# Scaling gathered embedding rows: from one VectorE multiplication per group to one ScalarE activation per tile

## The chip, the core and the metric

The kernel runs on one core of a Trainium2 chip. The metric is device time in microseconds of one launch. A core has TensorE (PE in the profile: matmuls, with PEld for its weight loads), VectorE (DVE), ScalarE (ACT), GpSimd (POOL) and SyncE (SP); they run their own instruction queues and wait for each other on semaphores.

## The reference

A recommendation tower for 2048 samples. Each sample picks one row of 64 numbers from each of 26 tables; with a dense vector they go through a layer-normalised interaction block and a small MLP. Cut to what matters:

```python
e = stack([tbl_n[ids[:, n]] for n in range(26)], axis=1)            # 2048 x 26 x 64, gathered
x = layer_norm(dense @ Wd.T, gd, bd)                                # 2048 x 128
y = layer_norm(einsum('bnd,ed->bne', e, Ws), gs, bs)                # each row: 64 -> 128, normalised
y = einsum('bne,pn->bep', y, Wsi)                                   # 26 rows -> 32
y = layer_norm(y, gsi, bsi)
T = concat([x[:, None], swapaxes(y, 1, 2)], axis=1)                 # 33 x 128 per sample
Z = einsum('bnd,bmd->bnm', T, T)[:, tril]                           # 528 products
z = layer_norm(Z @ Wl.T, gl, bl) * (arange(512) < 384)
h = relu(concat([z, dense], axis=1) @ W_top1 + b_top1)
y = relu(h @ W_top2 + b_top2) @ W_top3
```

The first normalisation divides each gathered row's projection by its standard deviation. The kernel works out that deviation from the row alone (a quadratic form with the matrix `gram`) and multiplies the 64 numbers of the row by its reciprocal before the projection.

## The kernel before

The batch is cut into 16 blocks of 128 samples; a block's 128 x 26 rows are 26 tiles of 128 rows, one row per partition, 64 numbers wide. The tiles of a block fall into four groups, of 8, 6, 6 and 6 tiles (`GROUPS`). A unit is 32 samples; four units make a block, and unit u needs the groups up to its own number. Each engine's body is a loop over slots, one slot per unit (64 in all, u = 0 to 63; s is the slot's number within a pass of 8 slots). The order of work in every queue is written out by hand. The first two and the last two passes are unrolled; the four between them are a loop of two turns.

GpSimd does nothing but gather: 416 indirect DMAs, one per tile, into two buffers `rows[0]` and `rows[1]` (L447). Before it refills the buffer of group q - 8, it waits for `rows_scaled` of that group (L444).

What the other engines do for group q and unit u in a slot:

- TensorE: `y_mm(u)` (projection, into `y_ps`), `transposes(u+2)` (waits for the gathered group), `u_mm(u+1)` (the first sum over 26 rows, reads `rows_n`, waits for `rows_scaled`), a piece of the MLP head for an earlier block, `gram_mm(u+2)`, another head piece, `z_mm(u)`.
- ScalarE: `row_std_f(u+1)` (square root of the rows' variances, L733), an early head piece (`head_early`: `o_square` in slots 0 and 4, `z_put` in 1 and 5, `h1_act`, `yo_copy` and `packed_high_f` in 2 and 6), `z_copy(u-1)` (L762), `put_x(u)` (L744), `y_square(u)` (L750, reads `y_ps`), `turn_copy(u+2)` (L727), `u_copy(u+1)` (L739), `y_std_f(u)` (L756), a late head piece.
- VectorE: `scale_rows(u+1)` (`row_inv`, L923, then `rows_n`, L926), an early head piece, `y_reduce(u)` (L933), `normalise(u)` (`y_inv` L937, `items` L940), `gram_reduce(u+2)` (`prod` L914, `row_var` L917).

The statistics of a group are ready one slot before its rows are used: row_var(u+1) comes at the end of slot u-1, row_std and row_inv at the beginning of slot u, the scaled rows right after, and `u_mm(u+1)` reads them in slot u. `row_std`, `row_inv`, `rows_n` and `y_sq` are single buffers. In passes 0 and 1 `prepare_slot` adds the preparation of the weights to slots 0 to 7 at the end of each engine's slot (two reductions for `wl_mean` on VectorE in slot 0, L987, for example).

Of the kernel before, what the change touches and what calls it, by code (L numbers as in the profile page):

```python
# [9 lines left out]
D_SPARSE = 64  # L10
# [9 lines left out]
P = 128  # L20
# [9 lines left out]
GROUPS = [(0, 8), (8, 14), (14, 20), (20, 26)]  # L30
# [41 lines left out]
def build_program(nc, table, ids, dense, size_c, base_c, eye, mask13, sel_p, sel_q,  # L72
# [5 lines left out]
    ALU = mybir.AluOpType  # L78
    ACT = mybir.ActivationFunctionType
    AX = mybir.AxisListType.X  # L80

    with ExitStack() as ctx:
        def sb(name, shape, dt=fp32):
            return ctx.enter_context(nc.sbuf_tensor(name, shape, dt))
# [4 lines left out]
        def sem(name):  # L89
            return ctx.enter_context(nc.semaphore(name))  # L90
# [7 lines left out]
        rows = [sb(f"rows{h}", [P, TILES, D_SPARSE]) for h in range(2)]  # L98
        rows_n = sb("rows_n", [P, TILES, D_SPARSE])
# [4 lines left out]
        row_inv = sb("row_inv", [P, 8])  # L104
# [134 lines left out]
        row_invd = sem("row_invd")  # L239
        rows_scaled = sem("rows_scaled")  # L240
        u_done = sem("u_done")
# [30 lines left out]
        def wait(eng, s, value):  # L272

            if not isinstance(value, int) or value > 0:
                eng.wait_ge(s, value)
# [13 lines left out]
        def at_end(i):  # L289
            return isinstance(i, int) and i == PASSES - 1  # L290

        def at_start(i):
            return isinstance(i, int) and i == 0
# [10 lines left out]
        def prepares(i):  # L304
            return isinstance(i, int) and i < 2
# [23 lines left out]
        def head_slots(i, per_slot, s):  # L329

            for back, step in per_slot.get(s % BLK_SLOTS, ()):
                o = s // BLK_SLOTS - back
                if not isinstance(i, int) or 0 <= 2 * i + o < BLOCKS:
                    step(i, o)
# [387 lines left out]
        def _(act):  # L722
# [6 lines left out]
            def row_std_f(q, v):  # L729
                n = GROUPS[v][1] - GROUPS[v][0]  # L730
                act.wait_ge(gram_sum, q + 1)
                wait(act, row_invd, q)
                nc.scalar.activation(row_std[:, 0:n], row_var[:, 0:n], ACT.Sqrt, bias=eps_sb[:],  # L733
                                     scale=1.0 / E_DIM).then_inc(row_stdd, 1)

            def u_copy_f(u, par):
                act.wait_ge(u_done, u + 1)
                wait(act, y_done, u - 1)
                nc.scalar.activation(u_sb[par][:], u_ps[:], ACT.Copy).then_inc(u_copied, 1)  # L739

            def put_x(u, par, i, h, v):
                wait(act, z_done, u - 1)
                src = x_t[:, bass.ds(i * BODY, BODY)].rearrange("p (j h v g) -> p h v j g", j=4, h=2, v=4)[:, h, v]
                nc.scalar.activation(items[par][:, :, 0].rearrange("p (j g) -> p j g", j=4), src,  # L744
                                     ACT.Copy).then_inc(x_put, 1)
# [13 lines left out]
            def z_copy(u, o, s):  # L759

                act.wait_ge(z_done, u + 1)
                nc.scalar.activation(  # L762
                    pairs[o][:, :, s * GSLOTS:(s + 1) * GSLOTS].rearrange("p q g -> p g q"),
                    z_ps[:, 0:GSLOTS * ITEMS].rearrange("p (g q) -> p g q", q=ITEMS),
                    ACT.Copy).then_inc(pairs_done, 1)
# [73 lines left out]
            def body(i, par):  # L839
                for s in range(SLOTS):  # L840
                    u = 8 * i + s
                    if not (at_end(i) and s == SLOTS - 1):
                        row_std_f(u + 1, (s + 1) % 4)
                    head_slots(i, head_early, s)
                    if prepares(i) and u - 1 in x_slots:
                        x_std_f(x_slots[u - 1])
                    if not (at_start(i) and s == 0):
                        z_copy(u - 1, (s - 1) // BLK_SLOTS % 2, (s - 1) % BLK_SLOTS)
                    put_x(u, s % 2, i, s // 4, s % 4)
                    y_square(u)  # L850
                    if not (at_end(i) and s >= 6):
                        turn_copy(u + 2, (s + 2) % 4)
                    if not (at_end(i) and s == SLOTS - 1):
                        u_copy_f(u + 1, 1 - s % 2)
                    y_std_f(u)
                    head_slots(i, head_late, s)
                    if prepares(i):
                        prepare_slot(u)
# [9 lines left out]
            def x_std_f(c):  # L868
                act.wait_ge(x_summed, c + 1)
                wait(act, x_invd, c)  # L870
                nc.scalar.activation(x_std[:], x_var[:], ACT.Sqrt, bias=eps_sb[:],
                                     scale=1.0 / E_DIM).then_inc(x_stdd, 1)

            def x_copy(c):
                act.wait_ge(x_turned, c + 1)
                nc.scalar.activation(x_t[:, c * X_CHUNK:(c + 1) * X_CHUNK], x_back, ACT.Identity, bias=bd_sb[:],
                                     scale=gd_sb[:]).then_inc(x_done, 1)
# [14 lines left out]
            x_std_f(0)  # L892
            turn_copy(0, 0)
            row_std_f(0, 0)
            x_copy(0)
            turn_copy(1, 1)
            u_copy_f(0, 0)
# [8 lines left out]
        def _(dve):  # L906
            V = nc.vector
# [8 lines left out]
                dve.wait_ge(gram_prod, q + 1)  # L916
                V.tensor_reduce(out=row_var[:, 0:n], in_=pr, axis=AX, op=ALU.add).then_inc(gram_sum, 1)  # L917

            def scale_rows(q, k_par, v):
                lo, hi = GROUPS[v]  # L920
                n = hi - lo
                dve.wait_ge(row_stdd, q + 1)
                V.reciprocal(row_inv[:, 0:n], row_std[:, 0:n]).then_inc(row_invd, 1)  # L923
                dve.wait_ge(row_invd, q + 1)
                wait(dve, u_done, q - (2 if v < 3 else 3))
                V.tensor_tensor(rows_n[:, lo:hi, :], rows[k_par][:, lo:hi, :],  # L926
                                row_inv[:, 0:n].unsqueeze(2).to_broadcast([P, n, D_SPARSE]),
                                ALU.mult).then_inc(rows_scaled, 1)

            def y_reduce(u):  # L930
                dve.wait_ge(y_squared, u + 1)
# [90 lines left out]
            def body(i, par):  # L1022
                for s in range(SLOTS):
                    u = 8 * i + s
                    if not (at_end(i) and s == SLOTS - 1):
                        scale_rows(u + 1, (s + 1) // 4 % 2, (s + 1) % 4)
                    head_slots(i, head_early, s)
                    if prepares(i) and u - 1 in x_slots:
                        x_norm(x_slots[u - 1])
                    y_reduce(u)  # L1030
                    normalise(u, s % 2)
                    if not (at_end(i) and s >= 6):
                        gram_reduce(u + 2, (s + 2) // 4 % 2, (s + 2) % 4)
                    head_slots(i, head_late, s)
                    if prepares(i):
                        prepare_slot(u)
# [93 lines left out]


            gram_reduce(0, 0, 0)
            scale_rows(0, 0, 0)
            gram_reduce(1, 0, 1)

            passes(dve, body)
# [90 lines left out]
```

## Time and profile before

| | |
|---|---|
| median of 3 runs | 586.7 us |
| the runs | 582.47, 587.01, 586.7 us |
| the profiled execution | 584.21 us |
| its span on the core | 582.4 us |
| mean granted TensorE clock | 0.977 |
| instructions | 18192 |

The span is what the profile covers; the 1.8 us between it and the time of the same execution lie around it. In the profile, "busy" is the time in which at least one instruction of the engine ran; an instruction's duration is longer than the step from its start to the next start where the next one is taken up before it has ended. Idle time before an instruction is put down to what released it.

### The profile page before, as it was taken

What the parts mean: (1) busy time and instruction counts of PE and PEld (TensorE: products, weight loads), DVE (VectorE), ACT (ScalarE), POOL (GpSimd) and SP (SyncE); (2) the same over time, 40 slices, a digit from 0 to 9 for tenths busy, and PEclk for the clock granted to TensorE, in tenths of its full rate; (3) what the DMA queues carried; (4) which work ended last, traced back from release to release, by engine and by line L of the source; (5) the groups of instructions that cost most, each with busy time, mean ns of one, the idle gap of its engine ahead of it and who ended that gap; (6) DMA issues with size and microseconds to landing.
All of it is one profiled execution on the core that took longest, in us unless ns stands there. A gap on an engine that the chain in (4) does not pass through costs nothing.

```text
span 582.4 us, 18192 instructions
## 1 busy us (share of the span) xinstructions
PE 517.6 (89%) x7515; PEld 400.3 (69%) x7515; DVE 358.8 (62%) x583; ACT 300.2 (52%) x704; POOL 402.3 (69%) x420
## 2 busy tenths in 40 slices
PE   1687998999897999998879999988997979989987
PEld 0564576687776777766658777766776768767776
DVE  6657658776664666656545676757665664756610
ACT  1346644656455564555334656555465554556542
POOL 5777777777777777777777777777777777775000
PEclk9999969999999999999898999999999998999999
DMA  8521241323222141413122131413222231413020
GB/s 224 171 64 27 65 97 24 82 42 87 37 76 52 27 99 28 97 27 98 27 70 57 30 96 29 98 27 89 38 71 55 64 61 28 96 30 87 6 71 1
DMA packets 51750, 37.23 MB, mean 64 GB/s; under 512 B 32530, under 2 KB 41554, under 8 KB 51410
## 3 DMA queue, kind: packets, MB, share of 16 engines
q1 hardware_dynamic: 38066, 22.38, 13.9%
q0 software_dynamic: 13312, 13.66, 12.1%
q8 instruction: 61, 1.00, 0.7%
q14 instruction: 23, 0.18, 0.1%
q10 hardware_dynamic: 288, 0.01, 0.0%
HBM read 27.09 MB, written 8.92 MB: 62 GB/s over the span
## 4 chain that ended last, share of the span: by engine, by line
POOL 66%; issue 21%; PE 8%; DVE 2%; ACT 1%; DMA 1%; POOLq 0%; ACTq 0%; DVEq 0%
POOL rows L447 66%; PE head_ps L565 2%; DMA rows<-in_table,idx_all 1%; PE u_ps L499 1%; PE head_ps L599 1%; PE head_ps L654 1%; DMA base_sb<-in_base_c 0%; PE z_ps L527 0%; PE head_ps L621 0%; ACT head_mem L828 0%; PE head_ps L540 0%; PE head_ps L543 0%; PE head_ps L539 0%; PE head_ps L606 0%; PE y_ps L516 0%
## 5 line engine op out<-in xcount | busy, mean ns | idle before, releaser
L447 POOL DMA_INDIRECT rows<-in_table,idx_all x416 | 402.1, 967 | 131.5 <-issue 126.2
L933 DVE TENSOR_REDUCE y_sum<-y_sq 128x32 f32<-128x1024 f32 x64 | 78.0, 1219 | 83.1 <-ACT y_sq L750 81.9
L499 PE MATMUL u_ps<-pat,rows_n 128*64 128x192 f32 (+4 forms) x1024 | 85.0, 311 | 5.8 <-DVE rows_n L926 5.7
L499 PEld LDWEIGHTS u_ps<-pat,rows_n 128*64 128x64 f32 x1024 | 71.5, 142 | 18.0 <-issue 9.8
L733 ACT ACTIVATE row_std<-row_var,eps_sb 128x8 f32<-128x8 f32 (+1 forms) x64 | 19.2, 300 | 120.2 <-DVE row_var L917 114.3
L940 DVE TENSOR_TENSOR items<-y_ps,y_inv 128x1024 f32<-128x1024 f32 x64 | 78.4, 1224 | 2.2
L467 PEld LDWEIGHTS front_ps<-eye_sb,rows 128*128 128x128 f32 x208 | 22.5, 145 | 82.9 <-DMA rows<-in_table,idx_all 60.9
L750 ACT ACTIVATE y_sq<-y_ps 128x1024 f32<-128x1024 f32 x64 | 65.6, 1025 | 16.9 <-PE y_ps L516 15.9
L467 PE MATMUL front_ps<-eye_sb,rows 128*128 128x128 f32 x208 | 38.3, 299 | 33.0 <-DMA rows<-in_table,idx_all 32.9
L516 PE MATMUL y_ps<-u_sb,ws_g 64*128 64x512 f32 x256 | 66.6, 595 | 0.0
L527 PEld LDWEIGHTS z_ps<-items 128*32 128x32 f32 x4096 | 48.6, 110 | 21.3 <-issue 12.3
L527 PE MATMUL z_ps<-items 128*32 128x34 f32 x4096 | 58.1, 200 | 4.7 <-DVE items L940 4.4
L475 PE MATMUL front_ps<-gram,rows_t 128*128 128x128 f32 x416 | 60.3, 285 | 1.3 <-ACT rows_t L727 1.3
L475 PEld LDWEIGHTS front_ps<-gram,rows_t 128*128 128x128 f32 x416 | 54.1, 200 | 5.5 <-issue 3.5
L739 ACT ACTIVATE u_sb<-u_ps 128x512 f32<-128x512 f32 x64 | 38.2, 598 | 35.8 <-PE u_ps L499 35.6
L937 DVE RECIPROCAL y_inv<-y_std 128x32 f32<-128x32 f32 x64 | 22.6, 353 | 55.1 <-ACT y_std L756 53.9
L565 PE MATMUL head_ps<-head_mem,w_sb 128*128 128x128 f32 x384 | 54.2, 280 | 0.7 <-ACT head_mem L789 0.6
L762 ACT ACTIVATE pair_mem<-z_ps 128x272 f32<-128x272 f32 x64 | 40.6, 635 | 19.1 <-PE z_ps L527 19.0
L565 PEld LDWEIGHTS head_ps<-head_mem,w_sb 128*128 128x128 f32 x384 | 49.0, 196 | 1.1 <-ACT head_mem L789 1.1
L914 DVE TENSOR_TENSOR prod<-front_ps,rows 128x512 f32<-128x512 f32 (+1 forms) x64 | 37.4, 584 | 19.3 <-PE front_ps L475 19.0
L727 ACT ACTIVATE rows_t<-front_ps 128x512 f32<-128x512 f32 (+1 forms) x64 | 32.8, 513 | 22.6 <-PE front_ps L467 22.6
L565 PE MATMUL head_ps<-dense_sb,w_sb 128*128 128x128 f32 x256 | 44.3, 299 | 0.0
(122 smaller groups left out, 677.4 us busy)
## 6 DMA issues: line engine op xcount, KB each, us to landing
spill<-pair_mem SPq DMA_DIRECT2D x16, 544.0 KB
rows<-in_table,idx_all POOLq DMA_INDIRECT x416, 2.5
dense_mem<-in_dense SPq DMA_DIRECT2D x4, 512.0 KB, 5.1
dense_sb<-in_dense SPq DMA_DIRECT2D x32, 64.0 KB
head_mem<-in_wl SPq DMA_DIRECT2D x1, 1280.0 KB
w_sb<-in_w SPq DMA_DIRECT2D x1, 1280.0 KB, 6.6
packed<-spill SPq DMA_DIRECT2D x32, 30.0 KB
packed<-spill SPq DMA_DIRECT2D x16, 54.0 KB
```

The costliest lines, as they stand in the source:

```text
L447: pool.indirect_dma_start(rows[h][:, t, :], None, table, bass.IndirectOffsetOnAxis(ap=idx_all[:, at:at + 1], axis=0)).then_inc(gathered[h] ...
L467: ins = nc.tensor.transpose(front_ps[:, m * P:(m + 1) * P], src, eye_sb[:])
L475: ins = nc.tensor.matmul(front_ps[:, m * P:(m + 1) * P], rows_t[:, m * P:(m + 1) * P], gram[:], start=True, stop=True)
L499: ins = nc.tensor.matmul(u_ps[64 * x:64 * x + 64, (lo - b0) * PROJ:(hi - b0) * PROJ], rows_n[:, ch * CHUNK_TILES + t, :], pat[:, t, lo - t ...
L516: ins = nc.tensor.matmul(y_ps[:, x, :], ws_g[part, :], u_sb[par][part, :], start=False, stop=True)
L527: ins = nc.tensor.matmul(z_ps[32 * j:32 * j + 32, g * ITEMS:(g + 1) * ITEMS], t[:, 1:1 + PROJ], t, start=True, stop=True)
L565: ins = nc.tensor.matmul(h1_place(c), w1_sb[:, m, c * P:(c + 1) * P], x, start=(n == 0 and fresh), stop=(n == Z_CH + D_CH - 1), skip_group ...
L739: nc.scalar.activation(u_sb[par][:], u_ps[:], ACT.Copy).then_inc(u_copied, 1)
L750: nc.scalar.activation(y_sq[:].rearrange("p b q -> p (b q)"), y_ps[:].rearrange("p a n -> p (a n)"), ACT.Square).then_inc(y_squared, 1)
L762: nc.scalar.activation(pairs[o][:, :, s * GSLOTS:(s + 1) * GSLOTS].rearrange("p q g -> p g q"), z_ps[:, 0:GSLOTS * ITEMS].rearrange("p (g ...
L933: V.tensor_reduce(out=y_sum[:], in_=y_sq[:], axis=AX, op=ALU.add).then_inc(y_summed, 1)
L940: V.tensor_tensor(items[par][:, :, 1:1 + PROJ], y_ps[:].rearrange("p a (b q) -> p (a b) q", q=PROJ), y_inv[:].unsqueeze(2).to_broadcast([P ...
```

## The change

The multiplication of the rows moves from VectorE to ScalarE. VectorE keeps the reciprocals (`invert_rows`, in the place where `scale_rows` stood). On ScalarE a new `scale_rows` follows `row_std_f` at once: it waits for the reciprocals, and then makes one Copy activation for each tile of the group, 128 x 64, whose scale operand is that tile's column of `row_inv`; the last of them raises `rows_scaled`. The products and their buffers are the same. VectorE's reciprocal has a new wait, for `rows_scaled` of the group before, as `row_inv` is a single buffer.

```diff
+            def scale_rows(q, k_par, v):
+                lo, hi = GROUPS[v]
+                act.wait_ge(row_invd, q + 1)
+                wait(act, u_done, q - (2 if v < 3 else 3))
+                for t in range(lo, hi):
+                    ins = nc.scalar.activation(rows_n[:, t, :], rows[k_par][:, t, :], ACT.Copy,
+                                               scale=row_inv[:, t - lo:t - lo + 1])
+                ins.then_inc(rows_scaled, 1)
+
             def u_copy_f(u, par):
                 act.wait_ge(u_done, u + 1)
...
                     if not (at_end(i) and s == SLOTS - 1):
                         row_std_f(u + 1, (s + 1) % 4)
+                        scale_rows(u + 1, (s + 1) // 4 % 2, (s + 1) % 4)
                     head_slots(i, head_early, s)
...
             row_std_f(0, 0)
+            scale_rows(0, 0, 0)
             x_copy(0)
...
-            def scale_rows(q, k_par, v):
-                lo, hi = GROUPS[v]
-                n = hi - lo
+            def invert_rows(q, v):
+                n = GROUPS[v][1] - GROUPS[v][0]
                 dve.wait_ge(row_stdd, q + 1)
+                wait(dve, rows_scaled, q)
                 V.reciprocal(row_inv[:, 0:n], row_std[:, 0:n]).then_inc(row_invd, 1)
-                dve.wait_ge(row_invd, q + 1)
-                wait(dve, u_done, q - (2 if v < 3 else 3))
-                V.tensor_tensor(rows_n[:, lo:hi, :], rows[k_par][:, lo:hi, :],
-                                row_inv[:, 0:n].unsqueeze(2).to_broadcast([P, n, D_SPARSE]),
-                                ALU.mult).then_inc(rows_scaled, 1)
...
                     if not (at_end(i) and s == SLOTS - 1):
-                        scale_rows(u + 1, (s + 1) // 4 % 2, (s + 1) % 4)
+                        invert_rows(u + 1, (s + 1) % 4)
...
             gram_reduce(0, 0, 0)
-            scale_rows(0, 0, 0)
+            invert_rows(0, 0)
             gram_reduce(1, 0, 1)
```

## Rows read from the trace of the kernel before

**Rows 1.** The page's engines: busy us (share of the span) x instructions.
```profile
PE 517.6 (89%) x7515; PEld 400.3 (69%) x7515; DVE 358.8 (62%) x583; ACT 300.2 (52%) x704; POOL 402.3 (69%) x420
```

**Rows 2.** The page's chain that ended last, share of the span by engine.
```profile
POOL 66%; issue 21%; PE 8%; DVE 2%; ACT 1%; DMA 1%; POOLq 0%; ACTq 0%; DVEq 0%
```

**Rows 3.** Groups (busy us, mean ns, idle before), then waits (total us, times, longest).
```profile
L447 POOL DMA_INDIRECT rows<-in_table,idx_all x416 | 402.1, 967 | 131.5 <-issue 126.2 <-DVE idx_all L1072 5.0 <-DVE rows_n L926 0.3
L926 DVE TENSOR_TENSOR rows_n<-rows,row_inv 128x384 f32<-128x384 f32 x48 | 26.8, 559 | 2.3 <-DVE row_inv L923 0.2
L926 DVE TENSOR_TENSOR rows_n<-rows,row_inv 128x512 f32<-128x512 f32 x16 | 11.3, 704 | 0.6
...
PEld front_ps L467 <- DMA rows<-in_table,idx_all: 60.9, 36, 3.6
```

**Rows 4.** Timeline of ScalarE, single rows (start, duration): y_sq and o_square.
```profile
109.24 1.02 ACT L750 ACTIVATE y_sq<-y_ps 128x1024 f32<-128x1024 f32 x1
...
330.60 1.02 ACT L750 ACTIVATE y_sq<-y_ps 128x1024 f32<-128x1024 f32 x1 [0.59 <-PE y_ps L516]
...
336.17 0.58 ACT L782 ACTIVATE head_mem<-head_ps 128x512 f32<-128x512 f32 x1
...
337.07 0.63 ACT L762 ACTIVATE pair_mem<-z_ps 128x272 f32<-128x272 f32 x1
...
359.77 1.02 ACT L750 ACTIVATE y_sq<-y_ps 128x1024 f32<-128x1024 f32 x1 [0.31 <-PE y_ps L516]
...
549.70 1.02 ACT L750 ACTIVATE y_sq<-y_ps 128x1024 f32<-128x1024 f32 x1 [0.58 <-PE y_ps L516]
```

**Rows 5.** Timeline of one slot, ScalarE and VectorE (start, duration, idle before).
```profile
313.85 0.47 ACT L789 ACTIVATE head_mem<-head_ps 128x384 f32<-128x384 f32 x1
314.22 0.64 ACT L762 ACTIVATE pair_mem<-z_ps 128x272 f32<-128x272 f32 x1
...
314.88 1.02 ACT L750 ACTIVATE y_sq<-y_ps 128x1024 f32<-128x1024 f32 x1
315.80 0.48 ACT L727 ACTIVATE rows_t<-front_ps 128x384 f32<-128x384 f32 x1
...
320.24 0.30 ACT L733 ACTIVATE row_std<-row_var,eps_sb 128x6 f32<-128x6 f32 x1 [2.03 <-DVE row_var L917]
320.44 0.35 ACT L793 ACTIVATE head_mem<-head_ps,b1f 128x128 f32<-128x128 f32 x1
320.57 0.19 DVE L923 RECIPROCAL row_inv<-row_std 128x6 f32<-128x6 f32 x1 [0.37 <-ACT row_std L733]
...
321.37 0.64 ACT L762 ACTIVATE pair_mem<-z_ps 128x272 f32<-128x272 f32 x1
...
322.28 1.02 ACT L750 ACTIVATE y_sq<-y_ps 128x1024 f32<-128x1024 f32 x1 [0.21 <-PE y_ps L516]
...
327.91 0.30 ACT L733 ACTIVATE row_std<-row_var,eps_sb 128x8 f32<-128x8 f32 x1 [2.17 <-DVE row_var L917]
```

**Rows 6.** Timeline of ScalarE: five scaled Copies, a plain Copy.
```profile
60.05 3.17 ACT L828 ACTIVATE head_mem<-head_mem,fac 128x512 f32<-128x512 f32 x5 [3.82 <-PE head_ps L657]
...
541.61 0.25 ACT L802 ACTIVATE lines<-head_ps 1x128 f32<-1x128 f32 x1
541.77 0.51 ACT L778 ACTIVATE packed_h<-packed 128x384 fp32r<-128x384 f32 x1
```

**Rows 7.** Timeline, single rows: late reciprocal, stretched gather, loop stall.
```profile
41.60 2.88 DVE L987 TENSOR_REDUCE wl_mean<-head_mem 128x2 f32<-128x1024 f32 x2
...
300.87 0.56 DVE L926 TENSOR_TENSOR rows_n<-rows,row_inv 128x384 f32<-128x384 f32 x1
300.94 1.31 POOL L447 DMA_INDIRECT rows<-in_table,idx_all  x1 [0.31 <-issue]
...
303.83 0.32 PEld L513 LDWEIGHTS y_ps<-wss_rows,ws_b 64*128 64x128 f32 x2 [3.68 <-issue]
```

**Rows 8.** The page's granted TensorE clock in 40 slices, in tenths.
```profile
PEclk9999969999999999999898999999999998999999
```

## The prediction

> **What bounds the kernel now.** I read four views: the engines' busy time, the chain that ended last, the groups of instructions with the list of waits, and then the timeline of single slots. The first two name the gathers on GpSimd: it is busy only 69% [rows 1], but the rest of its time is issuing (126 us of "issue", one gather after another), and the chain is two thirds POOL L447 with 21% issue [rows 2]. 402.1 us busy plus 126.2 us of issue over 416 gathers is 1.27 us a gather [rows 3]. A cycle of four slots needs 26 of them: 33.0 us. GpSimd waited for a scaled group (the buffer it refills) once, for 0.3 us. TensorE, in contrast, waited 60.9 us in 36 places for gathered rows [rows 3]. So before the change the compute side keeps up with the gathers and waits for them.
>
> How much room has it? Four slots in a row without a wait for a gather, from y_sq at 330.60 to y_sq at 359.77, took 29.2 us [rows 4]. The room is 33.0 - 29.2 = 3.8 us per four slots, not quite 1 us a slot. Whatever makes a slot longer by more than that changes the bound.
>
> The timeline of a slot shows what would do it [rows 5]. ScalarE and VectorE hand one unit back and forth in a closed ring: y_sq (ACT, 314.88), y_sum, y_std, y_inv, items, then on VectorE prod and row_var, then row_std (ACT, 320.24), then z_copy, put_x and the next y_sq (322.28). ScalarE stands idle at the end of the first half, 2.03 and 2.17 us for row_var before its two row_std [rows 5]: nothing but VectorE's chain sets that time. This stretch, y_sq to row_std, is 5.36 us with a group of 6 tiles (314.88 to 320.24) and 5.63 with one of 8 (322.28 to 327.91) [rows 5]: 3 x 5.36 + 5.63 = 21.7 us per cycle. The rest of the slot, row_std to y_sq, was until now shared by slack: y_sq ends up waiting 0.2 to 0.6 us for y_ps (TensorE) [rows 4, 5].
>
> **The change, part by part.**
>
> *Removed from VectorE:* 64 multiplications, 26.8 + 11.3 = 38.1 us [rows 3]. VectorE does them between row_inv, which ends at 320.76, and y_sum, which cannot begin before the y_sq of 322.28 has ended at 323.30 [rows 5]. 0.56 us lie in this gap of 2.5 us, so their removal is worth nothing to the ring: 0. If the gap were gone, it would be 0.6 us a slot.
>
> *Added to ScalarE, the wait:* row_std starts, 0.33 us later row_inv starts on VectorE and takes 0.19 (320.24, 320.57) [rows 5]; the handover to the other engine costs 0.03 to 0.04 (row_std ends 320.54, row_inv starts 320.57) [rows 5]. The first scaling can start 0.56 us after row_std. Before, ScalarE went on after 0.20 us (320.44). The order is strict: o_square, z_put, h1_act, packed_high, z_copy, put_x, y_sq all stand behind this wait in ScalarE's queue, and TensorE's u_mm and VectorE's y_sum stand behind those. The waits for u_done and for rows_scaled on VectorE look two slots and one slot back; they are met long before.
>
> *Added to ScalarE, 26 activations per cycle (416 in all):* there is no 128x64 row with a scale operand. The same form with 512 elements is L828, five in 3.17 us [rows 6]. The last one's tail, 0.1 us as with y_sq (1.02 long, but the next starts after 0.92 [rows 5]), comes off: a step of 0.61 us. An element takes 0.83 to 0.86 ns (y_sq against z_put, 1024 and 384 elements, 0.92 and 0.37 us to the next start [rows 5]), so 512 account for 0.43, and about 0.185 us of each step is fixed, and row_std, 6 elements with a bias operand, frees ScalarE after 0.20 us [rows 5]. With 64 elements: 0.185 + 0.053 = 0.24 us. A low bound is the step of a plain Copy of 128 elements, 541.61 to 541.77, 0.16 us [rows 6]. A high bound is that they don't overlap at all: row_std's whole duration 0.30 plus 0.05, 0.35 us. I take 0.24, since L828 is the same function with the same kind of operand. 6 tiles: 1.44; 8 tiles: 1.92; a cycle: 6.24 us. The Trainium skill (ScalarE: Activation LUTs, Rules for kernel authors) budgets about 0.3 us plus 0.83 ns an element for each ACTIVATE with a pointer operand. That agrees with row_std's duration, 0.30 us, but not with its step to the next start; by it the scaling would be 26 x 0.353 = 9.2 us a cycle, which is the high bound's case.
>
> *The new ring.* Between y_sq and the next y_sq, per cycle: 21.7 (y_sq to row_std) + 4 x 0.56 = 2.2 + 6.2 scaling + the head's ScalarE steps 0.90 (o_square: 336.17 to 337.07), 0.37 (z_put: 313.85 to 314.22), 0.93 (h1_act, yo_copy, packed_high: 320.44 to 321.37) = 2.2 + z_copy and put_x, 4 x 0.53 = 2.1 (an estimate: in the slot at 314.22 they take 0.66 to y_sq with a wait for y_ps in it, and 32 elements of put_x can't need more than 0.1) [rows 4, 5]. Sum 34.5 us, 8.63 a slot, against 33.0 of the gathers. So the ring becomes the bound. TensorE does not: its work is the 29.2 us cycle, it would idle some 16%.
>
> *Over the kernel.* Slots 8 to 63: y_sq at 109.24 and at 549.70, 440.5 us before [rows 4]. After: 13 cycles x 34.5 = 448.6, the last three slots 8.3 + 8.8 + 6.6 (the last scales nothing), and the stall of 3.68 us where the loop's second turn begins on TensorE, until now paid out of the room [rows 7]: 476.0. That is +35.5. Slots 0 to 7 and the lead-in: the scaling of the first group on the way to the first y_sq, 1.92 instead of 0.69, +1.2; eight slots longer by 0.35 + 1.44 (1.92 for 8 tiles), 15.3; in slots 1, 4, 5 and 7 weight preparation on VectorE makes row_inv late (in slot 1 two reductions from 41.60 for 2.88 us, with row_inv behind them [rows 7]), which ScalarE did not wait for before, about +3; about 4 of all this disappears where TensorE waits for rows or works on its own. Together +15.5. After the last y_sq nothing changes (32.7 us to the span's end).
>
> Sum: 35.5 + 15.5 = +51.0. The profiled execution took 584.2 us (span 582.4), so 635.2; its time stands 2.5 below the median 586.7 of three. I predict 637 us. About 1% is what a measurement of this kernel can tell from no change.
>
> **The rivals.**
>
> 1. *The activations are cheap enough, the gathers stay the bound.* The ring meets 33.0 at 0.24 - 1.5/26 = 0.18 us a step, and the late start is made up only at some 0.1 us (no fixed cost beyond the 0.05 that plain Copies show: y_sq's 0.92 for 0.85 of elements). For it: plain Copies. Against: both rows with an operand show 0.19. Time: 34.5 - 26 x 0.14 = 30.9 a cycle, the 12 us of the beginning (at this price) are made up at 2 a cycle, 587 to 592.
>
> 2. *Faster: GpSimd is freed from VectorE.* A gather usually takes 0.945 us, the mean is 0.967 [rows 3]: 416 x 0.022 = 9 us are stretches, and the one at 300.94, 1.31 us, runs beside rows_n L926 of 300.87 [rows 7]. If two thirds of them stand beside L926 and go, and the ring stays below the gathers (under about 0.15 us a step), GpSimd ends 6 us sooner: 578 to 581. Against: it needs rival 1's price first, and then the beginning has to be made up too. The Trainium skill (SBUF — State Buffer, Who interferes with whom) says that a DVE instruction with two SBUF inputs contends with a GpSimd instruction that reads SBUF; by that rule this is the gain, and row 300.94 agrees.
>
> 3. *Activations one after the other, 0.35 us each.* 26 x 0.11 = 2.9 more a cycle, 13.5 cycles and the beginning: +43, 680. For it: the scale operand is a new column each time; against: L828 changes its column too.
>
> 4. *TensorE's clock falls.* The page's slices of 14.6 us grant TensorE 0.9 of the full clock or more nearly everywhere, but 0.6 in the sixth, 73 to 87 us, where the preparation of the weights made it wait [rows 8]: between its two levels, 1.2 and 2.4 GHz. With a gap of about 1.4 us in every slot this could come more often. Against: waits for gathered rows stood 36 times in the trace, 60.9 us together [rows 3], and the mean granted clock was 0.977 all the same. At the lower level for half of the 29.2 us cycle, TensorE would need up to 14.6 us more per cycle, against 5.3 of room: 13.5 cycles of that would be +125; I count one cycle in five so, +25: 662.
>
> **How the numbers follow.** Forecast (ring at 0.20 to 0.28 us a step, 619 to 654): 0.67. Rival 3: 0.10. Rival 4: 0.10. Rival 1: 0.09. Rival 2: 0.04. The price bounds of 0.16 and 0.35 give 637 - 26 x 0.08 x 13.5 - 4 = 605 and 680; the low end stays 605 and leaves rivals 1 and 2 out (0.13), the high end is drawn in to 676. Slower by over 1%: 0.67 + 0.10 + 0.10 = 0.87; within 1%: 0.09; faster: 0.04.
>
> **What would show it.** In the profile after: POOL gone from the head of the chain, which goes through rows_n on ACT and VectorE's y_sum, items, prod, row_var; y_sq to y_sq about 8.6 us on the mean in slots 8 to 60; ScalarE's busy time up by about 100 us to 400, VectorE's down 38 to 321; TensorE's wait for gathered rows falls from 60.9 us to under 15 and one for rows_n on ACT appears (1 to 2 us a slot); GpSimd ends near 534 to 545 us, long before the end; row_std to row_inv to rows_n as now, and a step of 0.24 us from activation to activation. The step is the number most able to make this wrong; next is whether y_sq to row_std keeps its 5.4 us when TensorE's u_mm comes later in it.

## The result

| | before | after |
|---|---|---|
| median | 584.68 us (5 runs) | 635.5 us (5 runs, 630.91 to 636.11) |
| profiled execution | 584.21 us | 630.91 us |
| its span | 582.4 us | 629.1 us |
| mean granted TensorE clock | 0.977 | 0.986 |

The ratio is 1.086, with a 95% interval of 1.083 to 1.089: slower by 50.8 us.

The page of the kernel after: engines (busy us, share of the span, instructions), the granted clock in 40 slices, and the chain that ended last.

```profile
PE 520.4 (83%) x7515; PEld 393.2 (63%) x7515; DVE 319.5 (51%) x519; ACT 383.4 (61%) x1120; POOL 399.2 (63%) x420
...
PEclk9998988899999999999998999999999999999999
...
ACT 37%; DVE 31%; issue 16%; PE 11%; DMA 2%; POOL 1%; ACTq 1%; DVEq 0%
```

Against [rows 1] and [rows 2]: GpSimd is gone from the chain, from two thirds to 1%; ScalarE and VectorE share two thirds of it. VectorE lost 39 us of work, ScalarE gained 83, and neither is anywhere near busy all the time.

Groups of the kernel after (busy us, mean ns, idle before), then its waits (total us, times, longest).

```profile
L447 POOL DMA_INDIRECT rows<-in_table,idx_all x416 | 399.0, 959 | 131.5 <-issue 126.5 <-DVE idx_all L1078 5.0
L741 ACT ACTIVATE rows_n<-rows,row_inv 128x64 f32<-128x64 f32 x416 | 106.2, 335 | 26.3 <-DVE row_inv L934 26.1 <-issue 0.3
...
DVE y_sum L939 <- ACT y_sq L759: 130.4, 64, 3.7
PEld u_ps L499 <- ACT rows_n L741: 65.9, 61, 4.2
PE u_ps L499 <- ACT rows_n L741: 50.6, 60, 3.9
...
PEld front_ps L467 <- DMA rows<-in_table,idx_all: 5.0, 2, 4.6
```

Against [rows 3]: VectorE's 64 multiplications have become 416 activations of 335 ns. TensorE's wait for gathered rows fell from 60.9 us in 36 places to 5.0 us in 2; it waits for rows_n instead.

The timeline of one slot and the next one's beginning, ScalarE and VectorE, the slot that answers to [rows 5] (start, duration):

```profile
345.69 0.30 ACT L733 ACTIVATE row_std<-row_var,eps_sb 128x6 f32<-128x6 f32 x1 [2.30 <-DVE row_var L928]
346.02 0.19 DVE L934 RECIPROCAL row_inv<-row_std 128x6 f32<-128x6 f32 x1 [0.37 <-ACT row_std L733]
346.24 1.54 ACT L741 ACTIVATE rows_n<-rows,row_inv 128x64 f32<-128x64 f32 x6 [0.26 <-DVE row_inv L934]
347.69 0.35 ACT L802 ACTIVATE head_mem<-head_ps,b1f 128x128 f32<-128x128 f32 x1
...
348.51 0.63 ACT L771 ACTIVATE pair_mem<-z_ps 128x272 f32<-128x272 f32 x1
348.94 0.27 ACT L753 ACTIVATE items<-x_t 128x32 f32 x1
349.03 1.03 ACT L759 ACTIVATE y_sq<-y_ps 128x1024 f32<-128x1024 f32 x1
...
354.66 0.30 ACT L733 ACTIVATE row_std<-row_var,eps_sb 128x8 f32<-128x8 f32 x1 [2.44 <-DVE row_var L928]
355.23 2.02 ACT L741 ACTIVATE rows_n<-rows,row_inv 128x64 f32<-128x64 f32 x8 [0.27 <-DVE row_inv L934]
...
357.67 1.02 ACT L759 ACTIVATE y_sq<-y_ps 128x1024 f32<-128x1024 f32 x1
```

The first scaling starts 0.55 us after row_std; six take 1.54 us and eight 2.02, so each further tile costs 0.24 us. row_std to y_sq is now 3.34 us here, where it was 2.04 in [rows 5], and y_sq no longer waits for y_ps: it starts the moment put_x has passed. y_sq to row_std kept its length: 5.63 us from 349.03 to 354.66.

Four slots in a row, single y_sq rows of ScalarE's timeline: the cycle, and the stretch that answers to [rows 4].

```profile
122.12 1.02 ACT L759 ACTIVATE y_sq<-y_ps 128x1024 f32<-128x1024 f32 x1
...
340.33 1.02 ACT L759 ACTIVATE y_sq<-y_ps 128x1024 f32<-128x1024 f32 x1
...
374.71 1.02 ACT L759 ACTIVATE y_sq<-y_ps 128x1024 f32<-128x1024 f32 x1
...
596.38 1.02 ACT L759 ACTIVATE y_sq<-y_ps 128x1024 f32<-128x1024 f32 x1 [0.59 <-PE y_ps L516]
```

340.33 to 374.71 are four slots: 34.4 us. From the y_sq of slot 8 (122.12) to that of slot 63 (596.38) it is 474.3 us, where it was 440.5.

Of the beginning, first the kernel before, then the one after: the y_sq of slot 0, and the 24 matmuls with which TensorE prepares the weights in slot 4.

```profile
35.39 1.02 ACT L750 ACTIVATE y_sq<-y_ps 128x1024 f32<-128x1024 f32 x1 [0.23 <-PE y_ps L516]
...
76.75 5.12 PE L668 MATMUL head_ps<-bl_sb,w_sb 128*128 128x1 f32 x24
```

```profile
40.04 1.02 ACT L759 ACTIVATE y_sq<-y_ps 128x1024 f32<-128x1024 f32 x1
...
84.68 2.74 PE L668 MATMUL head_ps<-bl_sb,w_sb 128*128 128x1 f32 x24
```

The same 24 matmuls took 5.12 us before and 2.74 us after. The granted clock was 0.50 in the first stretch, which is the lower level of 1.2 GHz, and 1.00, 2.4 GHz, in the second. These 2.4 us make the beginning of the profiled execution before longer, and they are no effect of the change: e1, which is the kernel before but for one wait, took 2.74 us for them too, and e2 took 5.12.

### The profile page after: what moved, and what is told of

Its sections match the earlier page's. It is cut to its first block, busy times and chain, and to the rows that moved or that the text cites. A ratio compares the mean times of both kernels' runs of the same rounds, so it can differ in the third digit from the quotient of the medians.

```text
span 629.1 us, 18598 instructions
## 1 busy us (share of the span) xinstructions
PE 520.4 (83%) x7515; PEld 393.2 (63%) x7515; DVE 319.5 (51%) x519; ACT 383.4 (61%) x1120; POOL 399.2 (63%) x420
## 4 chain that ended last, share of the span: by engine, by line
ACT 37%; DVE 31%; issue 16%; PE 11%; DMA 2%; POOL 1%; ACTq 1%; DVEq 0%
ACT rows_n L741 13%; DVE y_sum L939 11%; ACT y_sq L759 8%; DVE items L946 5%; DVE prod L925 4%; ACT pair_mem L771 4%; DVE row_var L928 4%; DVE y_inv L943 3%; ACT y_std L765 3%; ACT row_std L733 3%; PE u_ps L499 2%; DVE row_inv L934 2%; PE head_ps L565 2%; ACT head_mem L791 1%; PE front_ps L475 1%
## 5 line engine op out<-in xcount | busy, mean ns | idle before, releaser
L447 POOL DMA_INDIRECT rows<-in_table,idx_all x416 | 399.0, 959 | 131.5 <-issue 126.5
L499 PE MATMUL u_ps<-pat,rows_n 128*64 128x192 f32 (+4 forms) x1024 | 84.5, 309 | 50.8 <-ACT rows_n L741 50.6
L741 ACT ACTIVATE rows_n<-rows,row_inv 128x64 f32<-128x64 f32 x416 | 106.2, 335 | 26.3 <-DVE row_inv L934 26.1
L527 PE MATMUL z_ps<-items 128*32 128x34 f32 x4096 | 53.0, 200 | 27.4 <-DVE items L946 26.7
L527 PEld LDWEIGHTS z_ps<-items 128*32 128x32 f32 x4096 | 44.6, 110 | 48.7 <-DVE items L946 42.0
L565 PE MATMUL head_ps<-dense_sb,w_sb 128*128 128x128 f32 x256 | 43.0, 293 | 0.0
L928 DVE TENSOR_REDUCE row_var<-prod 128x8 f32<-128x512 f32 (+1 forms) x64 | 37.5, 586 | 2.2
```

Source lines behind the costliest of these rows:

```text
L447: pool.indirect_dma_start(rows[h][:, t, :], None, table, bass.IndirectOffsetOnAxis(ap=idx_all[:, at:at + 1], axis=0)).then_inc(gathered[h] ...
L499: ins = nc.tensor.matmul(u_ps[64 * x:64 * x + 64, (lo - b0) * PROJ:(hi - b0) * PROJ], rows_n[:, ch * CHUNK_TILES + t, :], pat[:, t, lo - t ...
L527: ins = nc.tensor.matmul(z_ps[32 * j:32 * j + 32, g * ITEMS:(g + 1) * ITEMS], t[:, 1:1 + PROJ], t, start=True, stop=True)
L565: ins = nc.tensor.matmul(h1_place(c), w1_sb[:, m, c * P:(c + 1) * P], x, start=(n == 0 and fresh), stop=(n == Z_CH + D_CH - 1), skip_group ...
L741: ins = nc.scalar.activation(rows_n[:, t, :], rows[k_par][:, t, :], ACT.Copy, scale=row_inv[:, t - lo:t - lo + 1])
```

## The experiments

All times are medians; ratios are to the kernel before, measured on the same chip. "Cycle" is the sum of the four median distances from y_sq to y_sq in slots 8 to 59, worked out from the timeline of each run. Where TensorE waits for gathered rows, it does so in a few long slots, which medians leave out: the kernel before has 31.1 us by this measure, and 32.0 in the mean of slots 8 to 63.

| kernel | us | ratio (95%) | cycle | first in the chain |
|---|---|---|---|---|
| e1 wait only | 587.8 | 1.005 (1.003 to 1.007) | 31.4 | POOL 63% |
| e2 additional Copies behind row_std | 599.7 | 1.024 (1.019 to 1.028) | 32.9 | ACT 38% |
| e3 additional Copies behind y_std | 585.1 | 1.000 (0.998 to 1.002) | 31.3 | POOL 69% |
| e4 scaling behind y_sq | 627.7 | 1.075 (1.069 to 1.082) | 33.2 | PE 60% |
| e5 the same, u_mm behind gram_mm | 592.7 | 1.015 (1.012 to 1.018) | 32.0 | PE 52% |
| e6 halves, 832 activations | 718.0 | 1.229 (1.225 to 1.233) | 39.5 | ACT 43% |
| e7 pairs, 208 activations | 595.6 | 1.019 (1.016 to 1.022) | 32.0 | DVE 34% |
| e8 VectorE multiplies too | 634.4 | 1.086 (1.083 to 1.089) | 34.4 | ACT 37% |
| e9 scaling behind y_std | 605.6 | 1.036 (1.034 to 1.038) | 33.1 | PE 39% |
| e10 its order alone | 600.3 | 1.027 (1.025 to 1.030) | 33.0 | PE 40% |
| e11 as e9, u_copy first | 585.4 | 0.999 (0.997 to 1.001) | 31.5 | POOL 54% |
| e12 its order alone | 586.5 | 1.002 (1.000 to 1.004) | 32.2 | POOL 58% |

### The two parts of the change, one at a time

e1, on the kernel before:

```diff
                         row_std_f(u + 1, (s + 1) % 4)
+                        act.wait_ge(row_invd, u + 2)
```

> The kernel before, with one part of the change alone: ScalarE waits for row_inv right after row_std, and VectorE goes on scaling the rows. Theory (a ring through ScalarE and VectorE; what makes it longer than the 33 us that 26 gathers take is the 26 activations): the wait is worth 0.36 us a slot, 1.4 a cycle, which the room of 3.8 us per cycle swallows; 584 to 589 us, GpSimd still at the head of the chain. Rival (standing still for VectorE in the middle of ScalarE's queue is what costs): most of the 50 us, 615 us or more.

587.8 us. The wait alone costs 3.2 us (2 to 4), and GpSimd still heads the chain. In this profile GpSimd ends at 537.1 us instead of 534.0, because its gathers take 974 ns in the mean instead of 967; why they do was not tested. The rival, that standing still in the middle of the queue is what costs most of the 50 us, falls.

e2, on the kernel before:

```diff
+            def extra_acts(v):
+                for t in range(GROUPS[v][1] - GROUPS[v][0]):
+                    nc.scalar.activation(spare[:, t, :], ones_sb[:, 0:D_SPARSE], ACT.Copy, scale=eps_sb[:])
...
                         row_std_f(u + 1, (s + 1) % 4)
+                        extra_acts((s + 1) % 4)
```

> The kernel before, with the other part alone: as many scaled Copies of 128x64 as the group has tiles run on ScalarE right behind row_std, from constant data into a spare buffer; VectorE scales the rows as before. The Copies are additional work that the output does not use. Theory: the ring is that of the changed kernel (34.4 us a cycle) without the wait, 1.44 less: 32.9, just about the gathers' 32.5 to 33, plus what the first slots lose, for which there is hardly room to make up: 600 to 612 us. Rival (the wait and the handover cost, the activations run in gaps): 584 to 589.

599.7 us, just under the stretch given, with a cycle of 32.9 us as worked out. The activations alone, without the wait and without any data of the scaling, move the bound from GpSimd to the ring.

The two parts do not add up: alone they cost 3 and 15 us, together 51. As long as the gathers bind, the wait hides in the room. Once the activations have used the room up, it counts in full: from e2 to the changed kernel the cycle grows from 32.9 to 34.4 us, by 1.5, and the wait was priced at 1.4. In the profiled executions slots 8 to 63 grow by 14.2 us from the kernel before to e2 and by 19.6 from e2 to the changed kernel; the y_sq of slot 8 comes 2.5 us later in e2, and 10.4 later again in the changed kernel.

e3, the same Copies at another place:

```diff
                     y_std_f(u)
+                    if not (at_end(i) and s == SLOTS - 1):
+                        extra_acts((s + 1) % 4)
```

> As the run with the additional Copies behind row_std, but they stand behind y_std, where ScalarE idles about 2 us until row_var arrives. They are additional work that the output does not use. Theory (the place in the ring costs, not ScalarE's load): they fill that idle time, 584 to 592 us, although ScalarE is as busy as in the changed kernel (near 400 us). Rival (ScalarE's load or its contention with other engines costs): as with the early ones, 600 us or more.

585.1 us: nothing. The page and the groups of e3:

```profile
PE 516.7 (89%) x7515; PEld 397.9 (68%) x7515; DVE 359.2 (62%) x583; ACT 390.6 (67%) x1112; POOL 402.3 (69%) x420
...
L739 ACT ACTIVATE spare<-ones_sb,eps_sb 128x64 f32<-128x64 f32 x408 | 103.4, 334 | 0.0
```

ScalarE is busier than in the changed kernel (390.6 us against 383.4) and the kernel is as fast as before. The same 408 instructions cost 15 us between row_std and y_sq and nothing between y_std and row_std. So it is the place in the ring that costs, not ScalarE's load.

### The price of one activation

e6 on the changed kernel, and below it e7:

```diff
                 for t in range(lo, hi):
-                    ins = nc.scalar.activation(rows_n[:, t, :], rows[k_par][:, t, :], ACT.Copy,
-                                               scale=row_inv[:, t - lo:t - lo + 1])
+                    for c in (slice(0, D_SPARSE // 2), slice(D_SPARSE // 2, D_SPARSE)):
+                        ins = nc.scalar.activation(rows_n[:, t, c], rows[k_par][:, t, c], ACT.Copy,
+                                                   scale=row_inv[:, t - lo:t - lo + 1])
```

```diff
-                for t in range(lo, hi):
-                    ins = nc.scalar.activation(rows_n[:, t, :], rows[k_par][:, t, :], ACT.Copy,
+                for t in range(lo, hi, 2):
+                    ins = nc.scalar.activation(rows_n[:, t:t + 2, :], rows[k_par][:, t:t + 2, :], ACT.Copy,
                                                scale=row_inv[:, t - lo:t - lo + 1])
```

> The changed kernel with each tile's activation cut into two of 32 elements: 832 activations, the same elements. Theory (a fixed 0.185 us per activation plus 0.83 ns an element, all of it in the ring): a step of 0.21 us, 11.0 us a cycle instead of 6.2, +4.8 in each of 13.75 cycles and +11 in the first slots: about 710 us. Rival (the elements or the wait are what costs): 635 to 645 us.

> The changed kernel with one activation for two neighbouring tiles, 128 elements, which both take the first one's reciprocal (half the rows are scaled by the wrong factor): 208 activations. Theory: a step of 0.29 us, 3.8 us a cycle instead of 6.2, the ring at 31.9 us falls just below the gathers, which then bound it while the first slots' loss is hardly made up: 590 to 600 us. Rival (the cost is the wait for row_inv): 625 us or more.

718.0 and 595.6 us; e6 took 8 us more than was expected, with a cycle that grew by 5.2 us where 4.8 had been worked out. e7 leaves out the second tile's own reciprocal. One group of 8 tiles on ScalarE in e6, and in e7:

```profile
405.72 3.50 ACT L742 ACTIVATE rows_n<-rows,row_inv 128x32 f32<-128x32 f32 x16 [0.27 <-DVE row_inv L935]
```

```profile
402.15 1.28 ACT L741 ACTIVATE rows_n<-rows,row_inv 128x128 f32<-128x128 f32 x4 [0.27 <-DVE row_inv L934]
```

The step is the run's time less its last one's duration, over the number less one: 32 elements, (3.50 - 0.31) / 15 = 0.213 us; 64, (2.02 - 0.335) / 7 = 0.241; 128, (1.28 - 0.39) / 3 = 0.296. That is 0.185 us for each instruction and 0.87 ns for each element. Of the 6.3 us of scaling in a cycle 4.8 are the fixed part of 26 instructions. Rows cut in halves make the kernel 82 us slower with not one element more.

### VectorE's side

e8, on the changed kernel:

```diff
                 V.reciprocal(row_inv[:, 0:n], row_std[:, 0:n]).then_inc(row_invd, 1)
+                flat = pat[:].rearrange("p t s q -> p (t s q)")[:, 0:n * D_SPARSE]
+                V.tensor_tensor(spare[:, 0:n * D_SPARSE], flat, flat, ALU.mult)
```

> The changed kernel, and VectorE still multiplies as many elements as before from two constant operands in SBUF into a spare buffer behind row_inv (additional work that the output does not use). Theory (VectorE's multiplication lay in a gap of the ring, so that its removal gave nothing): the same as the changed kernel within 1%, 630 to 641 us; the gathers' mean goes back from 0.959 to about 0.967 us without moving the end. Rival (the removal gave something back and the activations cost more than measured): 645 us or more.

634.4 us, the same as the changed kernel. e8 gives VectorE 35.3 us of multiplications back, of the 38.1 that the change took, and it costs nothing: their removal had no value there. Its gathers:

```profile
L448 POOL DMA_INDIRECT rows<-in_table,idx_all x416 | 403.9, 971 | 131.5 <-issue 125.9
```

Their mean is back from 959 to 971 ns, although nothing waits for them. This holds in all the profiles: in the seven kernels in which VectorE multiplies two SBUF operands the mean is 967 to 974 ns, in the seven in which it does not it is 955 to 961. In the kernel before, 25 gathers took over 1.0 us, and 18 of them ran beside a rows_n multiplication.

### Can ScalarE do it for nothing?

e4 moves the scaling behind y_sq, on the changed kernel. The last hunk is TensorE's order:

```diff
                         row_std_f(u + 1, (s + 1) % 4)
-                        scale_rows(u + 1, (s + 1) // 4 % 2, (s + 1) % 4)
...
                     y_square(u)
+                    if not (at_end(i) and s == SLOTS - 1):
+                        scale_rows(u + 1, (s + 1) // 4 % 2, (s + 1) % 4)
...
-                    if not (at_end(i) and s == SLOTS - 1):
-                        u_copy_f(u + 1, 1 - s % 2)
                     y_std_f(u)
+                    if not (at_end(i) and s == SLOTS - 1):
+                        u_copy_f(u + 1, 1 - s % 2)
...
-                    if not (at_end(i) and s == SLOTS - 1):
-                        u_mm(u + 1, (s + 1) % 4)
                     head_slots(i, head_early, s)
+                    if not (at_end(i) and s == SLOTS - 1):
+                        u_mm(u + 1, (s + 1) % 4)
```

> The changed kernel with the same 416 activations at another place: behind y_sq instead of behind row_std, u_copy behind y_std, and on TensorE u_mm behind the early head piece, so that the scaled rows have time. Theory: off the stretch from row_std to y_sq the scaling costs the ring only what y_std and turn_copy start later, 0.4 to 1 us a slot; the ring is 29 to 32 us a cycle and the gathers bound again: 582 to 592 us, with shorter stretches in the gathers at best 580. Rival (any 26 activations per cycle more on ScalarE cost about the same): 620 us or more.

627.7 us: the expectation missed by 36 us. The time lies where the rival put it, that any 26 activations a cycle cost about the same, but e3 has shown that this is not so. The waits and the chain of e4:

```profile
PEld u_ps L499 <- ACT rows_n L741: 83.6, 62, 3.9
PE u_ps L499 <- ACT rows_n L741: 71.4, 62, 3.6
...
PE 60%; ACT 21%; issue 11%; DVE 4%; DMA 1%; POOL 1%; ACTq 1%; DVEq 0%
```

The rows now come too late for TensorE, which stands 1.15 us in each slot (71.4 over 62) on top of a cycle that needed 29.2 us of its own work. The ring through y_sq was relieved and another one, through u_mm, took its place; the y_sq of slot 8 came 18 us later than in the kernel before. The expectation had priced the delay of y_std and had taken it that u_mm, behind the head piece, gave the rows time enough.

e5 puts u_mm behind gram_mm, and the scaling behind rows_t. Against e4:

```diff
                     y_square(u)
-                    if not (at_end(i) and s == SLOTS - 1):
-                        scale_rows(u + 1, (s + 1) // 4 % 2, (s + 1) % 4)
                     if not (at_end(i) and s >= 6):
                         turn_copy(u + 2, (s + 2) % 4)
+                    if not (at_end(i) and s == SLOTS - 1):
+                        scale_rows(u + 1, (s + 1) // 4 % 2, (s + 1) % 4)
...
                     head_slots(i, head_early, s)
-                    if not (at_end(i) and s == SLOTS - 1):
-                        u_mm(u + 1, (s + 1) % 4)
...
                         gram_mm(u + 2, v)
+                    if not (at_end(i) and s == SLOTS - 1):
+                        u_mm(u + 1, (s + 1) % 4)
```

> The changed kernel with ScalarE's scaling behind y_sq and rows_t, u_copy behind y_std, and on TensorE u_mm behind gram_mm (in the run before it stood in front of gram_mm, waited 0.8 to 1.4 us for rows_n in each slot and TensorE became the bound). Theory: with 3 us of TensorE's own work between the transposes and u_mm the rows are there in time; y_std starts 0.45 to 0.9 us later, the ring is 30 to 32 us a cycle, below the gathers: 583 to 592 us with GpSimd at the head of the chain again. Rival (26 more activations on ScalarE cost 30 us or more wherever they stand in its order): 615 us or more.

592.7 us, at the edge of what was given. The cycle of 32.0 is under the gathers' 33.0, but by too little to make up the start (y_sq of slot 8 at 114.7 instead of 109.2): from slot 0 on TensorE waits 1.5 us in all for gathered rows, and GpSimd does not lead the chain. TensorE still waits 26.6 us for rows_n.

e9 puts the scaling where e3 had found room, behind y_std, u_mm just ahead of z_mm, and u_copy into the next slot, ahead of z_copy. e10 is the kernel before with that order of u_mm and u_copy alone. e9 against the changed kernel; e10 has its lines without those of scale_rows:

```diff
                         row_std_f(u + 1, (s + 1) % 4)
-                        scale_rows(u + 1, (s + 1) // 4 % 2, (s + 1) % 4)
                     head_slots(i, head_early, s)
...
                     if not (at_start(i) and s == 0):
+                        u_copy_f(u, s % 2)
                         z_copy(u - 1, (s - 1) // BLK_SLOTS % 2, (s - 1) % BLK_SLOTS)
...
-                    if not (at_end(i) and s == SLOTS - 1):
-                        u_copy_f(u + 1, 1 - s % 2)
                     y_std_f(u)
+                    if not (at_end(i) and s == SLOTS - 1):
+                        scale_rows(u + 1, (s + 1) // 4 % 2, (s + 1) % 4)
...
-                    if not (at_end(i) and s == SLOTS - 1):
-                        u_mm(u + 1, (s + 1) % 4)
                     head_slots(i, head_early, s)
...
                     head_slots(i, head_late, s)
+                    if not (at_end(i) and s == SLOTS - 1):
+                        u_mm(u + 1, (s + 1) % 4)
                     z_mm(u, s % 2)
```

> The changed kernel with ScalarE's scaling where the additional Copies cost nothing, behind y_std; TensorE's u_mm stands just before z_mm, and u_copy goes to the next slot, in front of z_copy (and TensorE waits once for the prepared weights before the first o_mm, which u_mm's wait had covered). Theory: nothing is left in the ring, TensorE's own work of 29 to 30 us a cycle is below the gathers', the first slots' loss is made up, and the gathers bound, now without the stretches beside VectorE's multiplication (397.5 us busy instead of 402.1): 578 to 584 us, 0 to 1% faster than before. Rival (26 activations more on ScalarE always cost): 600 us or more.

> The kernel before, VectorE scaling, with only the new order of u_mm and u_copy of the run behind y_std. Theory (the gathers bound, GpSimd's stretches stay): 582 to 587 us, as before; if the run behind y_std is faster than this one, by up to 5 us, it is by the gathers' shorter time. Rival (the order is what gains): as fast as the run behind y_std.

605.6 and 600.3 us: both expectations missed. The order itself costs 16 us, the activations in it 5 more. So e9 lies where its rival put it, but most of the loss is there without the activations. A wait of e10:

```profile
PE y_ps L513 <- ACT u_sb L741: 56.7, 45, 1.8
```

row_std, the head's early piece, u_copy, y_mm and y_sq had become a ring of their own, with o_square, z_put and h1_act ahead of u_copy. e11 and e12 set u_copy right behind row_std, ahead of the head piece:

```diff
                         row_std_f(u + 1, (s + 1) % 4)
+                    if not (at_start(i) and s == 0):
+                        u_copy_f(u, s % 2)
                     head_slots(i, head_early, s)
...
-                        u_copy_f(u, s % 2)
                         z_copy(u - 1, (s - 1) // BLK_SLOTS % 2, (s - 1) % BLK_SLOTS)
```

> The run behind y_std took 605.6 us because its own rearrangement made a new ring: row_std, the early head piece, u_copy, y_mm, y_sq. Here u_copy stands right behind row_std, ahead of the head piece, so that 0.90, 0.37 and 0.93 us of head work leave that chain. Theory: the cycle falls from 33.1 to about 31 us, below the gathers; with the first slots' loss of 3 to 4 us mostly made up 580 to 588 us. Rival (the activations themselves, not the chain through u_copy, are what is left): 600 us or more.

> The kernel before, VectorE scaling, with only the order of the run with u_copy first. Theory: bound by the gathers, 582 to 587 us. The difference to the run with ScalarE scaling then shows what the activations cost where ScalarE idles, against 4 to 5 us of shorter gathers: within 5 us either way. Rival (ScalarE's 106 us of activations cost wherever they stand): this one faster by 15 us or more.

585.4 and 586.5 us: with ScalarE doing all 416 scalings the kernel is as fast as before. The page of e11, engines and chain:

```profile
PE 512.5 (88%) x7515; PEld 394.1 (68%) x7515; DVE 319.0 (55%) x519; ACT 392.9 (67%) x1120; POOL 399.5 (69%) x420
...
POOL 54%; issue 19%; PE 11%; ACT 7%; DVE 6%; DMA 2%; ACTq 0%; DVEq 0%
```

The first wait of TensorE's matmuls for gathered rows behind the beginning (behind 60 us), in the kernel before and then in e11:

```profile
153.65 0.66 PE L467 MATMUL front_ps<-eye_sb,rows 128*128 128x128 f32 x4 [1.62 <-DMA rows<-in_table,idx_all]
```

```profile
511.38 0.66 PE L467 MATMUL front_ps<-eye_sb,rows 128*128 128x128 f32 x4 [1.24 <-DMA rows<-in_table,idx_all]
```

Up to there the engines work off what the late start left behind, at the pace of the ring. The kernel before has caught up with the gathers at 154 us; e11, with a cycle of 31.5, only at 511, shortly before the last gather. e11 is as fast, but with next to no room left.

The change of engine alone, e11 against e12, is worth nothing measurable: 585.4 (584.6 to 586.3) against 586.5 (584.9 to 590.9). No version was found that beats the kernel before: in e1, e3, e11 and e12, the ones that come close, the gathers lead the chain as they did before (54% to 69%).

## Why the prediction was right, point by point

- *What bounds the kernel before: the gathers.* Shown: e3 and e11 give ScalarE 103 and 105 us of activations more and take as long.
- *The room of 3.8 us in a cycle:* that is the distance from 29.2 to the gathers' 33.0, and not all of it can be used, since the late start is made up out of it. The kernel before needs 440.5 us for slots 8 to 63; less about 3.0 for the loop's stall, over 13.75 cycles, that is 31.8 us (an estimate). By it 2.6 us are free. It fits e7 and e5, whose cycle of 32.0 is under 33.0 and which are slower by 12 and 9 us, and e2: (32.9 - 31.8) x 13.75 = 15 us, and its slots 8 to 63 grew by 14.2. The sum of the prediction compares whole stretches and does not hang on the 3.8.
- *The ring y_sq, y_sum, y_std, y_inv, items, prod, row_var, row_std.* Its first half, y_sq to row_std, kept 5.36 and 5.63 us, although TensorE's u_mm came later in it.
- *The wait, 0.56 us from row_std to the first scaling:* 0.55.
- *The step of an activation, 0.24 us, from L828:* 0.241. The fixed 0.185 us, read off instructions eight times as long, is what e6 and e7 give too. The duration, 335 ns, is close to the 0.35 us of rival 3, and the Trainium skill's budget (ScalarE: Activation LUTs, Rules for kernel authors) agrees with that duration; consecutive activations overlap by 0.09 us, and so rival 3 fell.
- *The cycle, 34.5 us:* 34.4. Slots 8 to 63 took 474.3 us, 476.0 were predicted; of the loop's stall of 3.68 us about 3.0 came through (the two slots behind it took 10.12 and 9.97 us where 8.78 and 8.26 are usual).
- *The start, +15.5 us:* this term was too large. y_sq of slot 8 came at 122.12, +12.9. y_sq of slot 0 came at 40.04 instead of 35.39: 1.4 us because the first group of rows arrived later in this execution, and 3.3 us where the terms count 1.2 and 1.8. The miss is in slots 0 to 7, which grew by 8.2 us (from 73.85 to 82.08), where the terms give 12 to 13. The term that was mis-sized is the 4 us allowed for what disappears: it came to some 8. About 2.4 of that are the 24 matmuls of slot 4, slow in the execution before and not in the one after, which the prediction took for part of the kernel. What the rest consists of was not tested.
- *After the last y_sq nothing changes:* 32.7 us both times.
- *Sum:* +51.0 predicted; +50.8 by the medians, +46.7 by the two profiled executions. Against the latter the start is 2.6 and slots 8 to 63 are 1.7 us too high. The profiled execution is the fastest of its five, so that the median agrees better than the terms do: that part is luck.
- *Removal from VectorE worth 0:* shown by e8.
- *Rival 1 and the threshold of 0.18 us a step:* not reached by the change. e7 goes below it, with 3.8 us of scaling in a cycle or 0.15 a tile. Its cycle of 32.0 is under the gathers', VectorE and ScalarE lead the chain all the same, and it ended at 595.6 us. That the late start is made up only at a price lower still is what rival 1 said.
- *Rival 2, GpSimd freed from VectorE:* the mechanism is there and too small. The gathers' busy time went from 402.1 to 399.0 us, and GpSimd ended at 531 us instead of 534, below the 534 to 545 that the prediction gave. Of the longer gathers more than two thirds, 18 of 25, did stand beside L926. The rule of the Trainium skill (SBUF — State Buffer, Who interferes with whom) agrees with e8, where additional multiplications of two SBUF operands brought the mean back to 971 ns.
- *Rival 4, a falling clock:* 0.986 in the mean. TensorE idles 17%, and behind the eighth slice only one, from 330 to 346 us, is under 0.9. The prediction read the 0.6 of [rows 8] as a stretch in which TensorE waited. It had waited 2.1 us for rows_n up to 74.07, but from 76 to 82 us it was busy throughout, at a granted clock of 0.50.
- *What would show it:* the chain, the cycle, VectorE's 319.5 us (321 predicted) and TensorE's wait for gathered rows (5.0 us, under 15 predicted) are as said. ScalarE's busy time rose to 383, not 400: the activations' own 106 us are there, but ScalarE's instructions follow each other more closely, and those that overlap do so by some 22 us more in sum. TensorE's wait for rows_n is 0.8 us a slot (50.6 over 60), not 1 to 2.

What did fail are expectations of experiments: e4, e9 and e10, each time for the same reason. The ring that was relieved was followed with care, and the queue into which the work was moved was not followed to its next consumer.

## What to carry to other kernels

An instruction moved from one engine to another is priced by the ring that it lands in, not by the busy share of either engine: here 39 us less on VectorE were worth nothing, and over 100 us more on ScalarE cost 51 us behind row_std with the wait for VectorE, 15 us in the same place without it, and nothing behind y_std once the order around them was right. A wait that costs 3 us alone costs 20 in slots 8 to 63 once the activations have used up the room. Many small activations cost their number: 0.185 us each before the first element, so one broadcast multiplication for a group is hard to replace by one activation per tile. Before moving work, lay out both the stretch it leaves and the one it enters, up to who waits for it and what that one waits for next; the room looked like 3.8 us in a cycle, some 2.6 could be used, and every rearrangement that used more than that became slower, whatever it relieved.

## What the runs showed of the hardware that was not expected

Consecutive ScalarE instructions with a scale operand start 0.185 us plus 0.87 ns an element apart, at 32, 64 and 128 elements alike, while each lasts 0.31 to 0.39 us; the line read from 512 elements held down to 32.

GpSimd's gathers took 967 to 974 ns in the mean beside VectorE's multiplications of two SBUF operands, and 955 to 961 without them.

TensorE's granted clock stayed up, 0.960 to 0.986 in the five executions of the changed kernel, although its idle time grew from 65 to 109 us and lies in gaps in every slot. That has an end: in e6, where TensorE was idle for 168 us, it was 0.936 to 0.943, and TensorE was busy for 547 us with the work that took 520. And the same 24 matmuls ran at a granted clock of 0.50 in one execution and 1.00 in another, 5.12 and 2.74 us, so that a single profile can hold 2 us that belong to no change.
